# The Gram chain of step 0 started inside the first chain, with a PSUM bank of its own, and three norms behind the tower with ScalarE's square root

## The edit

Step 0's chain no longer waits for `gram_bank`: it has half of `Y1`, and its product `gram_z(0)` stands right behind `gram_v(-1)`, its `gram_v(0)` ahead of layer 0, its `gram_r(0)` ahead of the first convolution. VectorE's step 0 is taken out of the step loop and put into the first chain. Two units of layer 0 that VectorE splits get banks of their own (`APART`). Six idle matmuls are taken out of the start, and three each from "layer 6 norm" and "last norm". In three norms behind the tower, seven VectorE instructions and two Newton steps become VectorE's `reciprocal` and ScalarE's `Sqrt`; small activations (`tiny`) load the tables of Sqrt, Gelu, Exp and Sigmoid ahead of their use.

```diff
@@ -82,7 +82,7 @@
 STEP_FILL = {(1, "z"): 6, (STEPS, (4, 4)): 6, (STEPS, (6, 2)): 6}
 
 FILL = {"projection": 4, "layer 3 norm": 5, "layer 3 gelu": 4, "layer 4 norm": 12, "layer 4 gelu": 9, "layer 5 norm": 11, "layer 5 gelu": 6,
-        "layer 6 norm": 13, "token norm": 9, "layer 6 gelu": 3, "last norm": 12, "experts norm": 6, "experts input": 3}
+        "layer 6 norm": 10, "token norm": 9, "layer 6 gelu": 3, "last norm": 9, "experts norm": 6, "experts input": 3}
 
 GRAM_OPS, GRAM_FROM = 7, 3
 GRAM_LAST = STEPS - 2
@@ -93,9 +93,11 @@
 REST = TAPS[1] + TAPS[2]
 SECOND_CENTRED_BEFORE, SECOND_HIGH_BEFORE, SECOND_LOW_BEFORE = (1, ("L0", 0)), (1, ("L0", 1)), (1, (G0, 0))
 REST_HIGH_BEFORE = (2, ("L0", 0))
-START_FILL = {"loads": 7, "expanded": 1, "masked": 2, "products": 2, "roots": 6, "scaled": 5}
+START_FILL = {"loads": 7, "expanded": 1, "masked": 2, "products": 2, "roots": 3, "scaled": 2}
 
 EARLY_SPLITS = [(UNIT["L0", 1], 0), (UNIT["L0", 3], 0), (UNIT["L0", 4], 1)]
+APART = {EARLY_SPLITS[0]: 3, EARLY_SPLITS[1]: 4}
+EARLY_GRAM = 0
 
 
 
@@ -189,10 +191,23 @@
 
 
 
-def previous_user(place, u, n, staged=False):
+def bank_of(u, n):
+
+    return APART.get((u, n - BEHIND[u]), BANK[u])
+
+
+def previous_in_bank(u, n):
 
     for v, s in reversed(ORDER[:ORDER.index((u, n - BEHIND[u]))]):
-        if place[v] == place[u] and not (staged and in_bank(v, s + BEHIND[v])):
+        if bank_of(v, s + BEHIND[v]) == bank_of(u, n):
+            return v, s
+    return None
+
+
+def previous_staged(u, n):
+
+    for v, s in reversed(ORDER[:ORDER.index((u, n - BEHIND[u]))]):
+        if STAGE[v] == STAGE[u] and not in_bank(v, s + BEHIND[v]):
             return v, s
     return None
 
@@ -266,6 +281,12 @@
+        early_bank, apart_bank = (Y[1][:, 4 * k:4 * k + 4, :].rearrange("p t c -> p (t c)") for k in range(2))
+        E += [apart_bank, GB]
+
+        def gram_bank(g):
+
+            return early_bank if g == EARLY_GRAM else GB[:]
 
         def root_tiles(k, bank, at, width):
 
...
+        gram_root = {g: root_tiles("x", gram_bank(g), 32, 32)[:5] + [gram_bank(g)[:, 128:160]] for g in range(-1, GRAM_LAST + 1)}
 
         consts_in = sem("consts_in")
@@ -521,32 +542,36 @@
 
             def gram_z(g):
                 pe.wait_ge(x_in[(g + 1) % 2], x_loaded(g))
-                if g >= 0:
+                if g > EARLY_GRAM:
                     pe.wait_ge(xhl_done, g + 1)
+                if g == EARLY_GRAM + 1:
+                    wait_low(pe, *EARLY_SPLITS[1])
                 if active(G1, g):
                     pe.wait_ge(link[G1], G1_LINKS * g)
-                nc.tensor.matmul(GB[0:XROWS, :], gram[:], X[(g + 1) % 2][:], start=True, stop=True).then_inc(z_ready, 1)
...
                 last.then_inc(r_ready, 1)
 
             gram_z(-1)
             start_busy("products")
             gram_v(-1)
+            gram_z(EARLY_GRAM)
             start_busy("roots")
             gram_r(-1)
             start_busy("scaled")
+            gram_v(EARLY_GRAM)
 
             pe.wait_ge(w0_stacked, 1)
             pe.wait_ge(act_zero, 2)
@@ -557,6 +582,9 @@
                     pe.wait_ge(first_weights, 1)
                 if g == G2 and s == FIRST[G2] and begins:
                     pe.wait_ge(first_weights, 2)
+                if g == G1 and s == FIRST[G1] and begins:
+                    pe.wait_ge(xhl_done, EARLY_GRAM + 2)
+                    wait_low(pe, *EARLY_SPLITS[0])
                 if g == G3 and s == FIRST[G3] and begins:
                     pe.wait_ge(weights_ready, 1)
...
-                    nc.tensor.matmul(E[BANK[u]][:], W0P[rows, c, :], XHL[rows, 0, :], start=True, stop=False)
-                    nc.tensor.matmul(E[BANK[u]][:], w0_low[:, c, :], XHL[rows, 0, :], start=False, stop=False)
+                    if (u, s) == EARLY_SPLITS[1]:
+                        pe.wait_ge(xhl_done, 1)
+                    nc.tensor.matmul(E[bank_of(u, n)][:], W0P[rows, c, :], XHL[rows, 0, :], start=True, stop=False)
+                    nc.tensor.matmul(E[bank_of(u, n)][:], w0_low[:, c, :], XHL[rows, 0, :], start=False, stop=False)
                     pe.wait_ge(xhl_done, 1)
-                    nc.tensor.matmul(E[BANK[u]][:], W0P[rows, c, :], XHL[rows, 1, :], start=False, stop=True).then_inc(e_ready, 1)
+                    nc.tensor.matmul(E[bank_of(u, n)][:], W0P[rows, c, :], XHL[rows, 1, :], start=False, stop=True).then_inc(e_ready, 1)
                     return
...
@@ -647,9 +677,8 @@
                 else:
                     conv(G0, n, 0, 4)
                 if n == 1:
-                    gram_r(0)
+                    layer0(6, n)
                     conv(G0, n, 4, 2)
-                    layer0(6, n)
                     layer0(7, n)
                     conv(G0, n, 6, 2)
                 else:
@@ -703,14 +732,11 @@
                     keep_busy_before((6, 2), n)
                     conv(G2, n, 6, 2)
 
-            layer0(0, 0)
-            layer0(1, 0)
-            gram_z(0)
-            layer0(2, 0)
-            layer0(3, 0)
-            gram_v(0)
+            for c in range(QUAD):
+                layer0(c, 0)
+            layer0(QUAD, 0)
+            gram_r(EARLY_GRAM)
             conv(G0, 1, 0, 2)
-            layer0(QUAD, 0)
             layer0(QUAD + 1, 0)
             for n in range(1, STEPS + 1):
                 step(n)
@@ -928,9 +954,17 @@
             dve.wait_ge(w1_in, 16)
             chained(centre_mean(first))
             gram_rsqrt(-1)
+            gram_q(EARLY_GRAM)
+            gram_scale(-1)
             chained(centre(first))
-            gram_scale(-1)
             split_taps(first)
+            gram_rsqrt(EARLY_GRAM)
+            early_split(*EARLY_SPLITS[0])
+            gram_scale(EARLY_GRAM)
+            early_split(*EARLY_SPLITS[1])
+            dve.wait_ge(w2_in, 16)
+            chained(nc.vector.reduce_sum(Wsum[:, second], W[:, second, :], AX.X))
+            nc.vector.tensor_scalar(Wsum[:, second], Wsum[:, second], -1.0 / CH, None, ALU.mult).then_inc(second_link, 1)
 
             def step(n):
                 if active(G2, n - 1):
@@ -947,8 +981,6 @@
                 cast(2, n)
                 if n <= GRAM_LAST:
                     gram_q(n)
-                if n == 0:
-                    early_split(*EARLY_SPLITS[0])
                 if n == 1:
                     dve.wait_ge(w_in, 16)
                     nc.vector.reduce_sum(Wsum[:, rest], W[:, rest, :], AX.X).then_inc(w_mean, 1)
...
                 cast(3, n)
                 if n == JOIN_STEP:
                     for _ in join:
@@ -965,10 +997,6 @@
                     first_statistics(G2, n)
                 if n <= GRAM_LAST:
                     gram_scale(n)
-                if n == 0:
-                    dve.wait_ge(w2_in, 16)
-                    chained(nc.vector.reduce_sum(Wsum[:, second], W[:, second, :], AX.X))
-                    nc.vector.tensor_scalar(Wsum[:, second], Wsum[:, second], -1.0 / CH, None, ALU.mult).then_inc(second_link, 1)
                 cast(4, n)
 
             def centre_projection():
...
@@ -1592,10 +1620,21 @@
         def _(act):
             A = nc.scalar.activation
 
+            def root(n, factor=1.0):
+
+                act.wait_ge(S["over"], n)
+                A(rt[2][:], rt[1][:], ACT.Sqrt, scale=factor).then_inc(S["root"], 1)
+
+            act.wait_ge(S["tiny"], 1)
+            A(tiny[:, 2:3], tiny[:, 0:1]  , ACT.Sqrt)
+            root(1)
+            A(tiny[:, 3:4], tiny[:, 0:1], ACT.Gelu)
             act.wait_ge(S["e6"], 1)
 
             A(h6[:].rearrange("c (g b j) -> c b g j", g=GROUPS, b=BATCH),
               B[2][:, 0:NTOK].rearrange("c (b g j) -> c b g j", g=GROUPS, b=BATCH), ACT.Gelu, scale=gain_s[:, 6:7], bias=gains[:, 14:15]).then_inc(S["h6"], 1)
+            A(tiny[:, 4:5], tiny[:, 0:1], ACT.Sqrt)
+            root(2)
             act.wait_ge(S["fl_e"], 2)
             for dst in (ZH, z):
                 A(dst[:, g_cols(1)], B[FINAL_BANKS[1]][:, 0:TOK], ACT.Identity, scale=gain_s[:, 7:8], bias=gains[:, 15:16]).then_inc(S["z_a"], 1)
@@ -1611,8 +1650,7 @@
                 A(v2[:, some, :], values(bank, some), ACT.Square).then_inc(S["square"], 1)
             for bank, some in both:
                 A(raw[:, some, :], values(bank, some), ACT.Copy).then_inc(S["v_raw"], 1)
-            act.wait_ge(S["tiny"], 1)
-            A(tiny[:, 1:2], tiny[:, 0:1], ACT.Exp)
+            A(tiny[:, 5:6], tiny[:, 0:1], ACT.Exp)
             act.wait_ge(S["r2"], 1)
             act.wait_ge(S["padded"], 3)
             for g in range(GROUPS):
@@ -1650,13 +1688,15 @@
                     for g in range(GROUPS):
                         act.wait_ge(S["p0t"], max(g + 1, 2))
                         A(P[0][:, g, :, 0:GPOS], query_weights_turned(g), ACT.Copy).then_inc(S["p0_high"], 1)
-            A(tiny[:, 1:2], tiny[:, 0:1], ACT.Sigmoid)
+            A(tiny[:, 6:7], tiny[:, 0:1], ACT.Sqrt)
             for g in range(GROUPS):
 
                 act.wait_ge(S["ot"], 2 * (g + 1))
```

(76 more changed lines are left out.)

## The program it belongs to

```python
h = x[:, None, :]                               # (8, 1, 120000)
for w, g, b, s in zip(conv_ws, ln_gs, ln_bs, strides):   # taps 10,3,3,3,3,2,2; strides 5,2,2,2,2,2,2
    h = _conv1d(h, w, s)
    h = jnp.swapaxes(h, -2, -1)
    h = _fp32_layernorm(h, g, b)                # (x - mean) * rsqrt(var + 1e-5) * g + b
    h = jnp.swapaxes(h, -2, -1)
    h = jax.nn.gelu(h, approximate=False)
h = _fp32_layernorm(jnp.swapaxes(h, 1, 2), fln_g, fln_b) @ proj_w + proj_b
h = h + attention(_layernorm(h))                # 12 heads, query 0 softmax(qk), the others softmax(vv)
h = h + experts(_layernorm(h))                  # sigmoid gate, 2 of 4 groups, 2 of 8 experts, shared expert
```

## Where the time went without the edit

| | before |
|---|---|
| median of 3 runs | 263.56 us (263.39 to 264.04) |
| the profiled execution's own time | 263.27 us |
| its span, on the slowest core | 261.5 us (cores 258.4 to 261.5) |
| TensorE busy | 239.2 us (92%) |
| VectorE busy | 208.9 us (80%) |
| ScalarE busy | 157.0 us (60%) |
| GpSimd busy | 140.3 us (54%) |
| granted TensorE clock, mean of a core | 0.961 to 0.974 |

### Profiler output for the unedited kernel

How to read it: one execution, slowest core, us unless ns; L and a number is a source line. 1 busy time by engine, 2 the same in 40 slices (tenths; PEclk the granted TensorE clock), 3 DMA queues, 4 the chain that set the end, 5 groups by cost and what they waited for, 6 DMA issues and landing times. The chain is left out here.

```text
span 261.5 us, 7101 instructions; the slowest of 8 cores (258.4 to 261.5 us)
## 1 busy us (share of the span) xinstructions
PE 239.2 (92%) x2670; PEld 183.0 (70%) x2670; DVE 208.9 (80%) x722; ACT 157.0 (60%) x297; POOL 140.3 (54%) x164
## 2 busy tenths in 40 slices
PE   7999988999899999999998998799998998869994
PEld 2437866996899889899978997464444675726673
DVE  2667779999898899899884998977568968887975
ACT  2124769299758958895895663557112697725340
POOL 1503559759939867885986754393870050002351
PEclk9995999999999999999999999999999999599999
DMA  4601023014013203001600000000000000000001
GB/s 115 164 13 34 14 67 99 23 40 129 3 35 91 64 21 110 4 3 34 200 18 4 4 3 0 3 1 0 0 3 0 0 4 1 4 3 0 3 0 46
DMA packets 7555, 8.87 MB, mean 34 GB/s; under 512 B 1909, under 2 KB 6208, under 8 KB 7520
## 3 DMA queue, kind: packets, MB, share of 16 engines
q1 hardware_dynamic: 7326, 8.25, 11.0%
q10 hardware_dynamic: 194, 0.16, 0.3%
HBM read 6.76 MB, written 0.29 MB: 27 GB/s over the span
## 5 line engine op out<-in xcount | busy, mean ns | idle before, releaser
L420 POOL TENSOR_TENSOR act<-gelu,act 128x512 f16<-128x512 f32 (+2 forms) x91 | 94.8, 1050 | 48.7 <-ACT act L384 37.2
L585 PE MATMUL Y<-conv_w_high,act 128*128 128x128 f16 x1104 | 105.5, 221 | 4.2 <-POOL act L420 3.6
L585 PE MATMUL Y<-conv_w_low,act 128*128 128x128 f16 x552 | 97.4, 221 | 0.0
L1056 ACT ACTIVATE gelu<-E,ident_and_gains,gain_scaled 128x512 f32<-128x512 f32 (+2 forms) x91 | 68.3, 758 | 45.1 <-PE E L627 26.4
L585 PEld LDWEIGHTS Y<-conv_w_high,act 128*128 128x128 f16 x1104 | 88.7, 99 | 8.7 <-POOL act L420 5.7
L585 PEld LDWEIGHTS Y<-conv_w_low,act 128*128 128x128 f16 x552 | 54.6, 99 | 4.3 <-issue 0.9
L384 ACT ACTIVATE act<-gelu 128x512 f16<-128x512 f32 (+2 forms) x81 | 48.9, 610 | 0.8 <-POOL act L412 0.5
L846 DVE BATCH_NORM_STATS2 stats<-Y 128x6 f32<-128x256 f32 x96 | 36.4, 419 | 6.9 <-PE Y L585 6.5
L862 DVE TENSOR_TENSOR scaled<-Y,rsqrt_g 128x512 f32<-128x512 f32 (+3 forms) x49 | 30.6, 658 | 0.8
L607 PE MATMUL E<-ident_and_gains,scaled 128*128 128x128 f32 x186 | 28.7, 276 | 2.4 <-DVE scaled L862 2.3
L1965 POOL TENSOR_TENSOR hidden_low<-hidden,hidden_high 128x384 f16<-128x384 f32 x9 | 8.4, 932 | 34.9 <-ACT hidden_high L1676 34.9
(11 more groups left out here) (382 smaller groups left out, 436.1 us busy)
## 6 DMA issues: line engine op xcount, KB each, us to landing
windows_stacked<-windows_high_low SPq DMA_DIRECT2D x33, 40.0 KB
raw<-in_w SPq DMA_DIRECT2D x6, 192.0 KB, 2.6
raw<-in_w SPq DMA_DIRECT2D x12, 96.0 KB, 2.6
windows<-in_x SPq DMA_DIRECT2D x22, 40.0 KB
raw<-in_w SPq DMA_DIRECT2D x3, 288.0 KB, 3.6
conv_w<-in_wconv SPq DMA_DIRECT2D x1, 640.0 KB, 5.1
conv_w<-in_wconv SPq DMA_DIRECT2D x2, 192.0 KB, 3.8
w_qkv<-in_wqkv SPq DMA_DIRECT2D x1, 288.0 KB
```

What stands on the lines that cost most here:

```text
L420: ins = ops.tensor_tensor(act_cols(layer, 1, col, cols, s), gelu_place(u, n)[:, c:c + cols], act_cols(layer, 0, col, cols, s), ALU.subtract)
L585: last = nc.tensor.matmul(Y[YPAIR[g]][:, n, :], src[:, part, c:c + 255:2], wt_part[:, w + tap, :], start=(k == 0), stop=(k == 3 * taps - 1))
L1056: ins = nc.scalar.activation(gelu_place(u, n)[:, c:c + cols], E[BANK[u]][:, c:c + cols], ACT.Gelu, scale=gain_s[:, layer:layer + 1], bias= ...
```

## A guess before measuring

The prediction took chains of dependent work, not one engine's total, to set the time in the start and the norms behind the tower. It summed 263.56 - 2.0 (start) - 2.0 (norms) = 259.5 us, range 258.0 to 261.8.

## Timing with the edit

The kernel now needs 0.52% less time.

| | before | after |
|---|---|---|
| median of 20 runs | 263.97 us | 262.84 us |
| the profiled execution's own time | 263.27 us | 261.36 us |
| its span, on the slowest core | 261.5 us | 259.6 us |
| spans of its cores | 258.4 to 261.5 us | 258.1 to 259.6 us |
| VectorE, ScalarE busy | 208.9, 157.0 us | 207.8, 163.8 us |

The ratio is 0.9948, with a 95% interval of 0.9925 to 0.9971: 1.4 us faster (0.8 to 2.0), where 4.0 us were forecast. (A correction to the description of the kernel: the tower has 6 steps of 4096 columns, not 11. The ratio is of fast runs alone and leaves out a slow one of 286.36 us before the change.)

A forecast was written before the change was run, and what follows sets the result against it.

The forecast's parts named there:

- Three norms behind the tower: Behind the tower: 0.85 us gained on the path in each norm, 2.5 us, less table loads sticking out, leaves 2.0 us.
- each norm's new chain: Norms behind the tower: maximum, reciprocal and square root of about 0.2 us each plus two handovers, 0.7 us instead of 1.54.
- The table loads: ScalarE's loads of 1.28 us mostly fit its pauses; about 0.25 us each sticks out behind the first and third root.
- The start: Step 0's chain and layer 0: about 3.0 us gained there, of which 2.0 are counted at the end.
- the wait of 1.64 us for the stacked windows: Ahead of step 1's layer 0: windows scaled some 5 us earlier, so this wait of 1.64 us goes.
- the net of 1.4 us on TensorE: Start: 3.0 us of Gram matmuls leave TensorE's stretch, less 1.6 for later layer 0 (0.4) and first convolution (1.2).
- The rival named for a slower time: Low clock doubles layer 0's first units' 2.6 us, table loads fall on the path; about 265 us, chance of slower 0.05.
- The rival's table loads: In the slower case, two table loads fall on the path whole, 3.0 us against the 2.5 gained in the norms.

## Looking back

### Why the prediction was wrong

**The main cause.** Three norms behind the tower were to gain 2.0 us, and gained nothing, because the new code puts the limit and sum ahead of the reciprocal into SBUF instead of PSUM. In layer 6's norm this operation of VectorE takes 2.80 us instead of 0.18 and ends 0.04 us behind GpSimd's last operation on its masks. From its start to the scaling this norm took 1.73 us more than before (3.27 against 1.54), which ate the 0.9 us that each of the two others gained. The start's change alone, with the norms of before, gave the same ratio as the whole change, 0.9947 beside 0.9948. With only its destination put back to PSUM the kernel is at a ratio of 0.9838 to before (259.87 us) instead of 0.9948; with the destination left in SBUF and GpSimd's masks delayed until behind the norm, the operation took 0.58 us, and the ratio is 0.9872. The idle matmuls taken out of the tail were the lesser part: with them put back and the long operation left, the kernel took 262.52 us, at the same ratio of 0.9948. The Trainium skill, "SBUF — State Buffer", section "Who interferes with whom", says that VectorE's tensor_scalar, copy and cast can run in a mode that uses the SBUF ports shared with GpSimd, and that whoever comes second is blocked and not slowed. The trace agrees for tensor_scalar and cast, and here the loser waited for up to three GpSimd operations back to back, not for one.

**The step that failed.** The prediction priced each norm's new chain: "With a maximum, a reciprocal and a square root of about 0.2 us each ... I estimate 0.7". It carried the duration of the old first operation, 0.18 us with a PSUM destination, over to an operation with an SBUF destination beside a busy GpSimd. The diff shows the destination, and the trace before held the warning: a cast from SBUF to SBUF of 0.83 us that ends with GpSimd's masks, and takes 0.21 elsewhere.

**What held in the tail.** A norm was to gain 0.85 us, and the two away from GpSimd did: in the second, the changed kernel takes 0.65 us from the first operation to the scaling (197.54 to 198.19) against 1.55 before (197.63 to 199.18), and in the third 0.66 against 1.54. With the sum in PSUM the first takes 0.66 too. The table loads were 1.28 us each and were to stick out by about 0.25 us behind the first and the third root. With the sum in PSUM, the GELU behind the first starts 0.78 us after the start of TensorE's transposes where before it was 0.59, so 0.2 us; behind the third root nothing sticks out: in the changed kernel ScalarE's next activation stands 1.39 us behind the start of the scaling, as before the change. The tail's part with the PSUM destination is worth 0.9838 against 0.9947, 2.9 us, where 2.0 were forecast; the two intervals are 0.8 and 0.5 us to either side.

**The start.** It was forecast at 3.0 us, of which 2.0 were to come through: 3.0 us of Gram matmuls off TensorE's stretch, less 0.4 and 1.2 for what now stands ahead of layer 0 and the first convolution, plus the wait of 1.64 us for the stacked windows. With the start's change alone the kernel took 262.52 us, ratio 0.9947, 1.4 us (0.9 to 1.9), so this part fell short as well. The term that came true is the wait: 1.85 us in the mean of the cores, all gone. The term that failed is the net of 1.4 us on TensorE: in the mean of the cores it reached the last unit of step 0's layer 0 at 27.1 us, as before. Step 1's layer 0 started 2.1 us earlier, and 1.7 us of that were left at its fourth unit. The likely cause is the clock, of which the next paragraph tells; no run isolates it.

**The rival named for a slower time.** It said that with six fewer idle matmuls the granted clock stays low through layer 0's first units, doubles their 2.6 us and eats the start's gain. The first half came true: on core 1 the clock is 0.50 from about 9 to 26 us, and layer 0's first four units take 5.2 us, from 16.27 us on. In the mean of the cores they started 0.5 us later than before, and the first convolution, which now has a fifth unit and the third Gram product ahead of it, 0.9 us later, though the 3.0 us of Gram matmuls no longer stand among them. So it is likely that the clock took what the move saved on TensorE, but not the wait. With the six idle matmuls put back (and the sum in PSUM) three of the four cores of one die had the clock back there, and those four cores reached step 1's layer 0 in 12.5 us from layer 0's first unit instead of 14.1; the two slowest cores of that trace were still at half clock, and the kernel's time was the same, 259.90 beside 259.87 us. The rival's table loads stuck out by little, and what fell on the path in the tail was an operation that it didn't name.

**Luck.** With the sum in PSUM the kernel is 4.3 us faster than before, close to the 4.0 that were forecast. That isn't the forecast coming true: it is 1.4 and 2.9 us where 2.0 and 2.0 were named. The range from 258.0 to 261.8 us left no room for one of the two parts failing, and at 262.84 us one had failed and the other come short.

### What to carry to other kernels

When a short operation on the critical path gets another destination, look at what GpSimd does at that moment: here VectorE's tensor_scalar and casts from SBUF to SBUF stood still until it was done, and with a PSUM destination for the same four numbers per partition the kernel's gain went from 1.4 to 4.3 us. An instruction whose duration is many times that of its twins and that ends together with another engine's is a wait that the profile books as work. Idle matmuls cut to an expected saving should be cut after the saving has been seen in the trace. And a lead is read on the engine that carries the path, and over all cores: one core and one engine showed 3.1 and 3.7 us here, where 1.7 were kept.

### What the runs showed of the hardware

- A VectorE tensor_scalar of 128x4 fp32, SBUF to SBUF, took 0.17 us alone, 0.58 us behind the rest of a GpSimd memset and 2.79 to 2.80 us behind the rest of a memset and two tensor_tensor in a row. With the result in PSUM it took 0.17 us beside the same GpSimd work. A cast, SBUF to SBUF, took 0.21 us alone and 1.73 us beside GpSimd.
- When TensorE had idled 2.56 or 2.57 us, its granted clock went from 1.00 to 0.50, the lower level of 1.2 GHz, for about 3.4 us on six cores, and stayed at 1.00 on two. With three more idle matmuls ahead it idled 1.92 us, and the clock stayed at 1.00 on all eight.
- A trace can miss a stretch at half clock: on two cores the granted clock read 1.00 from 0 to 34 us while a matmul of layer 0 took 0.63 us, which takes 0.38 us at full clock.
- A change of ScalarE's table took 1.28 us for Sqrt, Gelu, Exp, Sigmoid and Silu alike.
